# The FFN's loop over four parts of its width, written out on every engine

### What does this kernel compute?

```python
# attention: 16 query heads of 128 in 4 groups, one K and V per group, causal
q = x @ w_q ; k, v = split(x @ w_kv)
ctx = softmax(mask(q @ k.T * 128 ** -0.5)) @ v
x = layernorm(x + ctx @ w_dense)
# FFN, width 2048; ternary(w) = clip(round(w / s), -1, 1) * s, s = mean(|w|) + 1e-8
up, gate = x @ ternary(W_up).T, x @ ternary(W_gate).T
x = layernorm(x + (silu(up) * gate) @ ternary(W_down).T)
```

### What was edited?

The five loops over c become Python loops, so the body stands four times in each engine's program. c is a plain number: the waits get constants, and each `If` is decided when the program is built, so a body that does not apply is not there. The order of the remaining instructions on each engine is the same.

```diff
@@ SyncE
-            with sp.Fori(0, C) as c:
+            for c in range(C):
                 for m in range(3 * ET):
...
-                with sp.If(c < C - 1):
+                if c < C - 1:
                     for m, (w, et) in enumerate(order0):
@@ GpSimd
-            with pool.Fori(0, C) as c:
+            for c in range(C):
                 for m in range(2 * ET, 3 * ET):
                     compare_below(2, c * PER_C, m, c * 3 * ET + m)
-                with pool.If(c < 1):
+                if c < 1:
                     batch_one_over_std(3)
-                with pool.If(c < C - 1):
+                if c < C - 1:
                     for m in range(3 * ET, 5 * ET):
                         compare_below(m % 2, c * PER_C, m, c * 3 * ET + m)
-                with pool.If(c > C - 2):
+                if c > C - 2:
                     for batches in range(B, 2 * B - 1):
                         batch_one_over_std(batches)
@@ ScalarE
-            with act.Fori(0, C) as c:
+            for c in range(C):
                 for u in range(N):
...
-                        with act.If(c > 0):
+                        if c > 0:
                             silu(c, u)
                             hidden_high(c, u)
@@ VectorE
-            with dve.Fori(0, C) as c:
+            for c in range(C):
                 for u in range(N):
...
-                            with dve.If(c < C - 1):
+                            if c < C - 1:
                                 ternary(which, e, m, c * 3 * ET + m)
...
-                        with dve.If(c > C - 2):
+                        if c > C - 2:
@@ TensorE
-            with pe.Fori(0, C) as c:
+            for c in range(C):
                 for u in range(N):
...
-                        with pe.If(c > 0):
+                        if c > 0:
                             slot()
                     if u in late_x1:
-                        with pe.If(c < 1):
+                        if c < 1:
                             for m in late_x1[u]:
                                 x1_transpose(m)
```

More of the change, by code:

```diff
@@ L321, in after @@
         def after(i, n):
-            return i + 1 if isinstance(i, int) else nc.s_assert_within(
-                i + 1, 1, n - 1, skip_runtime_bounds_check_because="under If(i < n - 1)")
+            return i + 1
         def source(piece, g):
@@ L711, in _ @@
                     if u in late_x1:
-                        with act.If(c < 1):
+                        if c < 1:
                             for m in late_x1[u]:
@@ L1028, in _ @@
                     else:
-                        with dve.If(c > 0):
+                        if c > 0:
                             slot()
@@ L1056, in _ @@
                     if u in late_x1:
-                        with dve.If(c < 1):
+                        if c < 1:
                             for m in late_x1[u]:
```

### What does the profiler show before the change?

One profiled execution on the slowest core, in us unless ns is written; L12 is line 12 of the kernel. 1 busy time (PEld: TensorE's weight loads), 2 busy tenths in 40 slices (PEclk: granted clock), 3 DMA queues, 4 the chain that ended last, 5 costly groups with the idle time before them and its releaser, 6 DMA issues.

```text
span 1100.5 us, 15833 instructions
## 1 busy us (share of the span) xinstructions
PE 1058.9 (96%) x5078; PEld 896.0 (81%) x5078; DVE 765.9 (70%) x2125; ACT 449.1 (41%) x1066; POOL 416.6 (38%) x304
## 2 busy tenths in 40 slices
PE   8799999999999999999999996979999999999997
PEld 6678888888888888888888885868887888788885
DVE  6778777777778777777779797864655345445656
ACT  4545454554555545555444534322222222222220
POOL 6685455363355353436335234440232022213101
PEclk9989999999999999999999999989999999999999
DMA  7766654555544555544453433311011011001022
GB/s 250 222 211 198 214 165 139 178 167 166 184 145 152 166 171 158 178 148 153 149 158 120 121 127 117 109 60 40 1 58 48 10 38 43 33 24 52 10 76 76
DMA packets 72306, 132.95 MB, mean 121 GB/s; under 512 B 7728, under 2 KB 40496, under 8 KB 72240
## 3 DMA queue, kind: packets, MB, share of 16 engines
q1 hardware_dynamic: 65328, 119.57, 34.6%
q10 hardware_dynamic: 6912, 12.59, 3.7%
HBM read 85.98 MB, written 46.14 MB: 120 GB/s over the span
## 4 chain that ended last, share of the span: by engine, by line
PE 87%; DVE 5%; POOL 2%; ACT 2%; issue 2%; DMA 1%; SPq 0%; POOLq 0%; DVEq 0%; ACTq 0%
PE ps L1098 64%; PE ps L1320 10%; PE ps L1133 10%; POOL raw L521 1%; DVE probs L867 1%; PE ps L1176 1%; DMA fraw<-in_w_down 1%; POOL pt_lo L497 1%; PE ps L1206 1%; ACT probs L643 1%; PE ps L1273 1%; DVE stats L762 1%; DVE turned L878 1%; ACT pt_hi L596 0%; PE ps L1151 0%
## 5 line engine op out<-in xcount | busy, mean ns | idle before, releaser
L497 POOL TENSOR_TENSOR pt_lo<-pt_lo,pt_hi 128x512 fp32r<-128x512 f32 (+1 forms) x128 | 199.5, 1580 | 365.5 <-ACT pt_hi L596 365.5
L643 ACT ACTIVATE probs<-probs,negmax 128x128 f32<-128x128 f32 (+3 forms) x256 | 140.9, 551 | 251.0 <-DVE negmax L919 251.0
L521 POOL TENSOR_SCALAR raw<-fraw,nthr 128x512 f32<-128x512 f32 x48 | 78.6, 1644 | 212.6 <-DMA fraw<-in_w_gate 128.5
L1098 PE MATMUL ps<-xt_hi,wa_hi 128*128 128x512 f32 x384 | 150.6, 392 | 0.0
L1098 PE MATMUL ps<-xt_lo,wa_hi 128*128 128x512 f32 x384 | 150.6, 392 | 0.0
L1098 PE MATMUL ps<-xt_hi,wa_lo 128*128 128x512 f32 x384 | 150.6, 392 | 0.0
L878 DVE STREAM_TRANSPOSE turned<-probs 128x256 f32<-128x256 f32 (+1 forms) x384 | 136.1, 380 | 2.2
L914 DVE CUSTOM_DVE_ANT_0 probs<-ps,mask 128x256 f32<-128x256 f32 (+2 forms) x192 | 105.1, 553 | 3.8 <-PE ps L1098 1.0
L867 DVE TENSOR_SCALAR probs<-probs,rinv 128x128 f32<-128x128 f32 (+3 forms) x256 | 104.7, 430 | 0.0
L1098 PE MATMUL ps<-kt,qt_hi 128*128 128x256 f32 (+2 forms) x384 | 103.4, 358 | 0.0
L1098 PE MATMUL ps<-wd_hi,mid_hi 128*128 128x512 f32 x256 | 101.8, 398 | 0.0
(11 more groups left out here) (134 smaller groups left out, 2342.7 us busy)
## 6 DMA issues: line engine op xcount, KB each, us to landing
aside<-turned SPq DMA_DIRECT2D x64, 640.0 KB, 3.0
pt_lo<-aside SPq DMA_DIRECT2D x256, 160.0 KB, 3.1
resid<-in_x_t SPq DMA_DIRECT2D x16, 256.0 KB, 6.7
raw<-in_w_q SPq DMA_DIRECT2D x16, 256.0 KB, 4.1
fraw<-in_w_up ACTq DMA_DIRECT2D x16, 256.0 KB, 3.7
raw<-in_w_dense SPq DMA_DIRECT2D x16, 256.0 KB, 4.0
resid<-in_x SPq DMA_DIRECT2D x4, 1024.0 KB, 7.3
fraw<-in_w_gate ACTq DMA_DIRECT2D x16, 256.0 KB, 2.8
```

Of the source, the lines that this page charges most:

```text
L497: nc.gpsimd.tensor_tensor(to, to.bitcast(F32), in_quarters(pt_hi[:, :], lo, hi).bitcast(F32), ALU.subtract).then_inc(pt_split, 1)
L521: nc.gpsimd.tensor_scalar(below[m % len(below)], fraw[:, m % FRAW, :], nthr[:, which:which + 1], None, ALU.is_lt).then_inc(below_done, 1)
L643: nc.scalar.activation(t, t, ACT.Exp, bias=negmax[:, n % 2, i:i + 1], scale=SCALE, accum_out=rowsum[:, n % 2, i:i + 1]).then_inc(exp_done, 1)
L1098: last = mm(bank_ap, w, v, start=n == 0, stop=n == len(terms) - 1)
```

### How long did it take before?

| | before |
|---|---|
| median of the runs | 1103.0 us |
| profiled execution, its own time | 1102.48 us |
| its span | 1100.5 us |
| busy: PE (TensorE) / DVE (VectorE) / ACT (ScalarE) / POOL (GpSimd) | 1058.9 / 765.9 / 449.1 / 416.6 us |
| share of PE in the chain that ended last | 87% |
| instruction queues q8 and q14 | 0.52 MB and 0.28 MB |
| instructions recorded | 15833 |

### What was expected?

The prediction took TensorE to bound the loop. Shortened hand-overs were to save 0.3 to 0.9 us in all, plus some tenths in the tail, giving 1102.2 us, range 1100.4 to 1103.8 us.

### Did it help?

Run time stayed within half a per cent, down by 0.29%.

The written-out kernel takes 1099.8 us (median of 7 runs, 1098.1 to 1100.88) against 1103.0 us: ratio 0.9971, 95% interval 0.996 to 0.9982, so about 3.2 us (2.0 to 4.4) faster. In a second comparison the ratio was 0.9985 (0.9974 to 0.9995). The profiled execution took 1100.79 us with a span of 1099.0 us; 15116 instructions are recorded instead of 15833, and the instruction queue q8 brought 0.66 MB instead of 0.52 MB.

What follows compares the result with a forecast made beforehand.

Steps and rivals of the forecast that it cites:

- its own jumps are free: TensorE's loop: jumps back, untaken branches and register waits hide behind matmuls; 48 across a jump take 10.88 us, 227 ns each.
- fed fast enough: Written-out program, three more loop copies: a straight stream suffices, as in attention, TensorE busy 240.00 of 240 us.
- the slower outcome: An engine of the down weights' chain waits for instructions, about 1 us in three parts: 1106 us; over 0.2% slower, chance 0.08.
- late chain of the down weights: Each part's last down tile: SyncE transfer 2.56 us, GpSimd comparison 2.07, VectorE tile 1.18; TensorE's three stalls total 1.6 us.
- 0.1 to 0.3 us a part: Hand-overs to the last down tile: constants shorten them, 0.3 to 0.9 us saved in all.
- hidden on the engines with slack: Loops of the engines other than TensorE: jumps, untaken branches and register waits hide behind matmuls, costing nothing there.
- ceiling of 1.6 us: TensorE's three stalls at the last down tile, at most 0.7 us each: removing all would give near 1101 us.

### Why was the prediction wrong?

The prediction was no change, 1102.2 us (1100.4 to 1103.8); measured were 1099.8 us, ratio 0.9971, and 0.9985 when repeated. The last tile of a part's down weights comes by a transfer, then a comparison on GpSimd, then a tile on VectorE, and TensorE waits for it. The main cause of the gain is that in parts 1 to 3 this comparison now starts ahead of another VectorE tile instead of behind it, because the hand-overs in front of it are shorter. It takes 1.57 us instead of 1.99 to 2.07, and TensorE's three waits, 1.6 us in all, are gone.

- That TensorE bounds the loop and its own jumps are free was right. With TensorE's loop alone written out the kernel took 1102.18 us, ratio 0.9998, and all 1.6 us of waits stayed. Across TensorE's jump 48 matmuls took 10.88 us, the pace of any 48. The Trainium skill, on the page "Runtime: NRT & Kernel Launch", section "Instruction fetch mechanics", warns that a taken branch whose target is not in the window already fetched stops an engine until the target has come. No such stop shows in this trace; whether the jump's target lay outside of that window, no run shows.
- That the written-out program is fed fast enough was right. The instruction queue q8 brought 0.14 MB more, and TensorE was busy for 50.00 of 50 us in the stretch where it had waited. The 1 us a part at which the slower outcome was priced came from no row, and no wait of that kind shows.
- That what is to be had lies in the late chain of the down weights was right. With the loops kept and the last tile's transfer given a buffer of its own, so that its comparison starts 2.8 us sooner, the kernel took 1099.29 us, ratio 0.9966, and TensorE waited nowhere for these weights.
- The step that failed is the size of that term: shorter hand-overs were to save "0.1 to 0.3 us a part". In part 1 they came to 0.35 us: SyncE's from 0.17 to 0.03, VectorE's first tile 0.10 sooner, and the transfer reached GpSimd 2.71 us after its issue instead of 2.82, a time that scatters from 2.70 to 2.99 by itself. But I took the comparison's 2.07 us as fixed. In it were 0.5 us that it pays for starting 0.10 us behind a VectorE tile of 0.74 us. The shorter hand-overs turned that order round, and the time from the comparison's start to the last tile's fell from 2.11 to 1.75 us, another 0.36. So the chain lost 0.71 us, as much as TensorE's wait of 0.69.
- That the shorter hand-overs turn the order and that the turn is needed, the other runs show. With no loop written out, or only that of TensorE, VectorE or GpSimd, it turned in none of 15 parts; in the written-out kernel's two profiles it turned in five of six. In parts 1 and 2 of the kernels with three or more engines written out, waits of 0.49 to 0.56 us stayed wherever the order had not turned, in one part of the written-out kernel's second profile too. Over ten profiles with three such parts each, the comparison starts at least 0.07 us ahead in seven parts, with 0 to 0.16 us of wait; of the other 23, all with a comparison of 1.96 to 2.12 us, 16 have a wait of 0.49 to 0.69 us, and seven, all of them the last part, 0 to 0.27. With all loops kept and only the VectorE tile made one slot sooner the comparison took 1.57 us in every part, the waits fell from 1.6 to 0.4 us, and the kernel took 1100.88 us, ratio 0.9985.
- That branches and register waits are hidden on the engines with slack was wrong in one place. In part 0 VectorE idled 1.04 us on its way into the loop, which made the last tile late enough to cost TensorE 0.35 us. With VectorE's loop written out, alone too, this is gone, and the order of starts has no part in it: part 0's comparison took 2.07 us in the written-out kernel.
- The ceiling of 1.6 us was too low as well. Behind a wait the 16 matmuls of the first two down tiles took 3.91 to 3.93 us instead of 3.63. In the records a matmul lasts 0.39 us and the next starts 0.23 us after it, so the first one behind a gap loses 0.16 us of overlap, and it lasts 0.49. Part 0 paid that too, without a wait in the view. Four times 0.28 to 0.30 us are 1.16 us, and 1.6 + 1.16 = 2.8 us. With the buffer of its own the time from TensorE's first transposes inside the loop to its last matmul fell by 2.87 us, and in the written-out kernel by 2.34 us, 0.35 of it in part 0.
- The sum: 2.34 us less in the loop, 0.36 us given back just in front of it, 0.19 us less outside the span, so 2.2 us by the profiles. That lies inside both measured intervals (2.0 to 4.4 us, and 0.6 to 2.9 in the repeat). The 0.36 us are scatter: 16 matmuls behind a wait of 7.8 us took 5.18 us before and 5.55 after, at a granted clock of 0.64 and 0.50 from 733 to 735 us, but 5.21 us in the written-out kernel with the tile one slot sooner. The rest of the first median is not assigned to any cause; the attention alone starts the FFN anywhere from 727.7 to 730.4 us in the profiles.

The Trainium skill names the collision: by the page "SBUF — State Buffer", section "Who interferes with whom", a VectorE instruction with two inputs from SBUF contends with a GpSimd instruction that reads SBUF, on a port pair that is an exclusive lock, and the order of issue decides who blocks. The trace agrees that the order decides who pays: 0.5 us for the comparison, or 0.34 us for the VectorE tile. It does not agree that the second one is held to the end: VectorE's tile that came 0.15 us second took 1.08 us instead of 0.74, though the comparison still ran 1.4 us.

### What carries over to other kernels?

Before pricing a shortened hand-over, look what runs beside the next step of its chain: an operation that takes 2.07 us in one place and 1.57 us in others may be in a collision, and here 0.1 us of shift turned it round. A gain that hangs on such an order also hangs on when a transfer lands. Removing the dependence with the loops kept brought 0.9966 by a buffer of its own and 0.9985 by the colliding tile one slot sooner, against 0.9971 and 0.9985 for the written-out kernel. The lowest ratios are those with the buffer of its own, 0.9966 (0.9953 to 0.9979) with loops and 0.9973 (0.9964 to 0.9982) without, which these runs do not tell apart.

### What was not expected of the hardware?

- The time from the issue of the same 256 KB transfer to the comparison behind it ranged from 2.70 to 2.99 us over the twelve profiles in which the comparison waits for it, about as wide as all the shortened hand-overs together.
- The time outside the span has a median of 1.93 to 2.01 us in four sets of the looped kernel's executions (1.80 to 2.13 in all) and of 1.80 and 1.83 us in the written-out kernel's (1.76 to 1.85). With SyncE, GpSimd and VectorE written out it is 1.96 us, as with loops, and with TensorE alone 1.93; with all but SyncE it is 1.81. So TensorE's or ScalarE's loop, besides the others, decides it; that was not tried apart.
- A comparison that starts behind the colliding VectorE tile takes 1.96 to 2.12 us instead of 1.57. A VectorE tile that starts 0.07 to 0.15 us behind the comparison takes 1.08 to 1.17 us instead of 0.74. It is not the order alone: with the third tile made sooner, VectorE's subtraction with two inputs from SBUF, 0.50 to 0.72 us behind the comparison, took 0.69 to 0.73 us, near its usual 0.68, but 1.06 us behind the long comparison of part 1 before. These runs do not say why.
